# Weight loads of the output projection issued one group ahead, and the quantization done in two halves

## What was changed

The loads and transposes of a group's `wo` weights become a function, which is called for groups 0 and 1 ahead of the loop and for group n+2 behind the last tile of group n (before: for each group at its head). In the quantization every operation from the scaled copy on is done for columns 0 to 1023 and then for columns 1024 to 2047, with its own buffers for each half, and each half is transposed by its own DMA. The other stages are as they were.

```diff
@@ -533,7 +533,7 @@
         u_v = u_sb[:, :].rearrange("p (tt o) -> p tt o", o=D)
         stats5_v = stats5[:, :].rearrange("p (t o s) -> p t o s", o=4, s=6)
         st5_t = [gb(f"st5_{i}") for i in range(8)]
-        for os_ in range(4):
+        def wo_prep(os_):
             so = os_ % 2
             woT_v = woT[so][:, :].rearrange("p (j o) -> p j o", o=512)
             for jp in range(2):
@@ -546,6 +546,15 @@
                     dma_tr(woT_v[:, :, (2 * jp + jj) * 128:(2 * jp + jj + 1) * 128],
                            wrow[r][:, jj * D:(jj + 1) * D],
                            reads=[wrow_b[r]], writes=[woT_b[so]])
+            return woT_v
+
+        wo_prep(0)
+        wo_prep(1)
+        for os_ in range(4):
+            so = os_ % 2
+            woT_v = woT[so][:, :].rearrange("p (j o) -> p j o", o=512)
+            if os_ + 2 < 4:
+                pass
             for tt in range(8):
                 bank = tt % 4
                 fns = [lambda e, jt=jt, tt=tt, bank=bank, woT_v=woT_v: e.matmul(
@@ -563,6 +572,8 @@
                 p.op(DV, lambda e, tt=tt, os_=os_: e.bn_stats(
                     stats5_v[:, tt, os_, :], u_v[:, tt, os_ * 512:(os_ + 1) * 512]),
                     reads=[u_t[tt]], writes=[st5_t[tt]])
+                if tt == 7 and os_ + 2 < 4:
+                    wo_prep(os_ + 2)
 
         sS2b.close()
         sS2.close()
...
@@ -640,25 +656,36 @@
             p.op(DV, lambda e: e.tensor_scalar(rscc[:, :], rmaxc[:, :], 1.0 / 127.0, None,
                                                op0=ALU.mult),
                  reads=[rmaxb], writes=[rscb])
-            p.op(AC, lambda e: e.activation(tr_[:, :], zr[:, :], AF.Identity, scale=scc[:, :]),
-                 reads=[zb, sccb], writes=[tb])
-            p.op(DV, lambda e: e.tensor_copy(i32r[:, :], tr_[:, :]), reads=[tb], writes=[i32b])
-            p.op(DV, lambda e: e.tensor_copy(kfr[:, :], i32r[:, :]), reads=[i32b], writes=[kfb])
-            p.op(DV, lambda e: e.tensor_tensor(dr[:, :], tr_[:, :], kfr[:, :], op=ALU.subtract),
-                 reads=[tb, kfb], writes=[db])
-            p.op(DV, lambda e: e.scalar_tensor_tensor(tr_[:, :], dr[:, :], 0.5, kfr[:, :],
-                                                      op0=ALU.is_ge, op1=ALU.add),
-                 reads=[db, kfb], writes=[tb])
-            p.op(DV, lambda e: e.scalar_tensor_tensor(kfr[:, :], dr[:, :], -0.5, tr_[:, :],
-                                                      op0=ALU.is_gt, op1=ALU.add),
-                 reads=[db, tb], writes=[kfb])
-            p.op(DV, lambda e: e.tensor_scalar(zr[:, :], kfr[:, :], 1.0, 127.0,
-                                               op0=ALU.subtract, op1=ALU.min),
-                 reads=[kfb], writes=[zb])
-            p.op(DV, lambda e: e.tensor_scalar(xqr[:, :], zr[:, :], -128.0, rscc[:, :],
-                                               op0=ALU.max, op1=ALU.mult),
-                 reads=[zb, rscb], writes=[xqb])
-            dma_tr(xq_v[:, :, tt * 128:(tt + 1) * 128], xqr[:, :], reads=[xqb], writes=[xq_t[tt]])
+            for hf in range(2):
+                sl = slice(hf * 1024, (hf + 1) * 1024)
+                tbh, dbh, i32bh, kfbh, xqbh = tb2[hf], db2[hf], i32b2[hf], kfb2[hf], xqb2[hf]
+                p.op(AC, lambda e, sl=sl, hf=hf: e.activation(
+                    tr2[hf][:, :], zr[:, sl], AF.Identity, scale=scc[:, :]),
+                    reads=[zb, sccb], writes=[tbh])
+                p.op(DV, lambda e, hf=hf: e.tensor_copy(i32r2[hf][:, :], tr2[hf][:, :]),
+                     reads=[tbh], writes=[i32bh])
+                p.op(DV, lambda e, hf=hf: e.tensor_copy(kfr2[hf][:, :], i32r2[hf][:, :]),
+                     reads=[i32bh], writes=[kfbh])
+                p.op(DV, lambda e, hf=hf: e.tensor_tensor(
+                    dr2[hf][:, :], tr2[hf][:, :], kfr2[hf][:, :], op=ALU.subtract),
+                    reads=[tbh, kfbh], writes=[dbh])
+                p.op(DV, lambda e, hf=hf: e.scalar_tensor_tensor(
+                    tr2[hf][:, :], dr2[hf][:, :], 0.5, kfr2[hf][:, :],
+                    op0=ALU.is_ge, op1=ALU.add),
+                    reads=[dbh, kfbh], writes=[tbh])
+                p.op(DV, lambda e, hf=hf: e.scalar_tensor_tensor(
+                    kfr2[hf][:, :], dr2[hf][:, :], -0.5, tr2[hf][:, :],
+                    op0=ALU.is_gt, op1=ALU.add),
+                    reads=[dbh, tbh], writes=[kfbh])
+                p.op(DV, lambda e, hf=hf: e.tensor_scalar(
+                    dr2[hf][:, :], kfr2[hf][:, :], 1.0, 127.0, op0=ALU.subtract, op1=ALU.min),
+                    reads=[kfbh], writes=[dbh])
+                p.op(DV, lambda e, hf=hf: e.tensor_scalar(
+                    xqr2[hf][:, :], dr2[hf][:, :], -128.0, rscc[:, :],
+                    op0=ALU.max, op1=ALU.mult),
+                    reads=[dbh, rscb], writes=[xqbh])
+                dma_tr(xq_v[:, hf * 8:(hf + 1) * 8, tt * 128:(tt + 1) * 128],
+                       xqr2[hf][:, :], reads=[xqbh], writes=[xq_t[tt]])
 
         if "dbg_xq" in dbg:
             dma_pg(dbg["dbg_xq"].rearrange("p (d t) -> p d t", t=T), xq_v, reads=xq_t)
```

More of the change, by code:

```diff
@@ L575, in build_nc @@
         zr = sb(sS4a, "zr", D, F32)
[L576 to L580, removed]
+        tr2 = [sb(sS4a, f"tr2_{i}", 1024, F32) for i in range(2)]
+        dr2 = [sb(sS4a, f"dr2_{i}", 1024, F32) for i in range(2)]
+        i32r2 = [sb(sS4a, f"i32r2_{i}", 1024, I32) for i in range(2)]
+        kfr2 = [sb(sS4a, f"kfr2_{i}", 1024, F32) for i in range(2)]
+        xqr2 = [sb(sS4a, f"xqr2_{i}", 1024, BF16) for i in range(2)]
+        tb2 = [gb("tr2_0"), gb("tr2_1")]
+        db2 = [gb("dr2_0"), gb("dr2_1")]
+        i32b2 = [gb("i32r2_0"), gb("i32r2_1")]
+        kfb2 = [gb("kfr2_0"), gb("kfr2_1")]
+        xqb2 = [gb("xqr2_0"), gb("xqr2_1")]
         rmaxc = sb(sS4a, "rmaxc", 1, F32)
@@ L594, in build_nc @@
         xq_v = xq_fm[:, :].rearrange("p (d t) -> p d t", t=T)
-        zb, tb, db, i32b, kfb, xqb = gb("zr"), gb("tr"), gb("dr"), gb("i32r"), gb("kfr"), gb("xqr")
+        zb = gb("zr")
         nmb = [gb("nmc0"), gb("nmc1")]
```

## The program it belongs to

```python
# per head: q, k pass a product of two 128x128 feature maps; chunked linear attention; RMS norm
o = o * jax.lax.rsqrt(jnp.mean(o * o, axis=-1, keepdims=True) + EPS) * norm_w
o = o.transpose(0, 2, 1, 3).reshape(B, L, D)
attn = o @ wo.T
x = _layernorm(x + attn)

def activation_quant(x):
    s = 127.0 / jnp.max(jnp.abs(x), axis=-1, keepdims=True)
    return jnp.clip(jnp.round(s * x), -128, 127) / s
xq = activation_quant(rms_norm(x))
g = jax.nn.silu(jnp.matmul(xq, jnp.sign(W_g).T))
u = jnp.matmul(xq, jnp.sign(W_u).T)
x = _layernorm(x + jnp.matmul(g * u, jnp.sign(W_d).T))
```

## Baseline

| | |
|---|---|
| time, median of 2 runs | 4660.0 us (4612.8 to 4707.3) |
| profiled execution, its own time | 4624.3 us |
| its span (slowest core; all cores 4563.5 to 4622.7) | 4622.7 us |
| PE busy | 2828.5 us (61%) |
| DVE busy | 1051.7 us (23%) |
| ACT busy | 700.3 us (15%) |
| PE matmuls of the output projection, L551 | 122.1 us busy, 159.5 us idle before them, by the DMA into woT |
| chain of waits | PE 42%, DMA 39%, DVE 8% |

### One profiled run, no edit

How to read it: one execution, slowest core, us unless ns; L and a number is a source line. 1 busy time by engine, 2 the same in 40 slices (tenths; PEclk the granted TensorE clock), 3 DMA queues, 4 the chain that set the end, 5 groups by cost and what they waited for, 6 DMA issues and landing times.

```text
span 4622.7 us, 36599 instructions; the slowest of 8 cores (4563.5 to 4622.7 us)
## 1 busy us (share of the span) xinstructions
PE 2828.5 (61%) x12480; PEld 1246.8 (27%) x12480; DVE 1051.7 (23%) x2034; ACT 700.3 (15%) x987; POOL 172.2 (4%) x269
## 2 busy tenths in 40 slices
PE   0556467827863878732252047869696869696850
PEld 0222223313331333311121013334242324242320
DVE  0111312222131212354115621111111111112024
ACT  0000000000000001244001222122222222131210
POOL 1000000000000000000000000000000000000000
PEclk9888688958986989855676578989898989898985
DMA  6666531071135114311642168585856767676643
GB/s 99 133 143 137 109 78 46 32 146 46 40 83 105 46 55 78 60 19 25 117 99 60 55 112 145 103 138 96 133 106 115 106 113 112 107 119 100 101 91 118
DMA packets 767894, 430.49 MB, mean 93 GB/s; under 512 B 707296, under 2 KB 707296, under 8 KB 762592
## 3 DMA queue, kind: packets, MB, share of 16 engines
q0 software_dynamic: 57504, 201.48, 23.3%
q1 hardware_dynamic: 701568, 176.34, 21.8%
q10 hardware_dynamic: 8640, 50.34, 3.1%
HBM read 369.36 MB, written 33.55 MB: 87 GB/s over the span
## 4 chain that ended last, share of the span: by engine, by line
PE 42%; DMA 39%; DVE 8%; issue 4%; ACT 4%; SPq 2%; DVEq 0%; POOL 0%; ACTq 0%; POOLq 0%
PE ps L290 12%; PE ps L717 11%; DMA wdT<-wdsg 11%; PE ps L341 10%; DMA ringg<-sgn 5%; PE ps L761 5%; DMA ringu<-sgn 4%; DMA wTh<-wkT_hbm 3%; DMA xrow<-xkv 2%; DMA xbf<-xrow 2%; DMA woT<-wrow 2%; DMA wvT<-wrow 2%; DMA wrow<-wk 1%; SPq L200 1%; DMA ktm<-k2fm 1%
## 5 line engine op out<-in xcount | busy, mean ns | idle before, releaser
L290 PE MATMUL ps<-xbf,wTh 128*128 128x512 bf16 x2560 | 632.9, 411 | 364.0 <-DMA wTh<-wrow 227.4
L761 PE MATMUL ps<-wdT,pgr 128*128 128x512 bf16 x2048 | 483.5, 401 | 311.1 <-DMA wdT<-wdsg 311.0
L717 PE MATMUL ps<-xq_fm,ringg 128*128 128x512 bf16 x2048 | 470.5, 384 | 267.5 <-DMA ringg<-sgn 267.5
L717 PE MATMUL ps<-xq_fm,ringu 128*128 128x512 bf16 x2048 | 478.6, 388 | 46.2 <-DMA ringu<-sgn 46.2
L290 PEld LDWEIGHTS ps<-xbf,wTh 128*128 128x128 bf16 x2560 | 266.2, 104 | 712.4 <-issue 461.6
L341 PE MATMUL ps<-wvT,xbf 128*128 128x512 bf16 x2048 | 453.8, 384 | 0.0
L761 PEld LDWEIGHTS ps<-wdT,pgr 128*128 128x128 bf16 x2048 | 207.4, 102 | 587.2 <-issue 372.7
L717 PEld LDWEIGHTS ps<-xq_fm,ringg 128*128 128x128 bf16 x2048 | 201.6, 99 | 516.3 <-issue 280.2
L314 ACT ACTIVATE t1s<-ps,c_bk 128x512 f32<-128x512 f32 x128 | 87.9, 687 | 1564.4 <-DMA wTh<-wkT_hbm 1043.5
L300 DVE CAST kqf<-ps 128x512 bf16<-128x512 f32 x160 | 110.7, 692 | 856.9 <-PE ps L290 856.9
L726 DVE TENSOR_TENSOR pgr<-ps,gsb 128x512 bf16<-128x512 f32 x128 | 88.5, 692 | 912.2 <-PE ps L717 880.9
(11 more groups left out here) (96 smaller groups left out, 1318.0 us busy)
## 6 DMA issues: line engine op xcount, KB each, us to landing
wrow<-wg POOLq DMA_DIRECT2D x32, 1024.0 KB, 10.0
wrow<-wu POOLq DMA_DIRECT2D x32, 1024.0 KB, 9.1
wds<-wd POOLq DMA_DIRECT2D x64, 512.0 KB, 5.9
wTh<-wkT_hbm ACTq DMA_DIRECT2D x48, 512.0 KB, 3.3
wvT<-wvT_hbm ACTq DMA_DIRECT2D x12, 2048.0 KB, 7.8
xrow<-xkv POOLq DMA_DIRECT2D x16, 1024.0 KB, 8.1
wrow<-wk POOLq DMA_DIRECT2D x8, 1024.0 KB, 11.4
wkT_hbm<-wTh POOLq DMA_DIRECT2D x16, 512.0 KB, 4.9
```

The costliest lines, as they stand in the source:

```text
L290: fns = [lambda e, dt=dt, bank=bank, half=half, wTv=wTv: e.matmul(PS[bank][:, :], wTv[:, dt, :], xbf_v[:, dt, half * 512:(half + 1) * 512] ...
L717: fns = [lambda e, dt=dt, half=half, bank=bank, rv=rv: e.matmul(PS[bank][:, :], rv[:, dt, :], xq_v[:, dt, half * 512:(half + 1) * 512], st ...
L761: fns = [lambda e, rt=rt, tt=tt, bank=bank, wdT_v=wdT_v: e.matmul(PS[bank][:, :], pgr_v[:, rt, tt * 128:(tt + 1) * 128], wdT_v[:, rt, :], ...
```

## Expected

It took GpSimd's DMA queue to bound the output projection and VectorE the quantization. A gain of 33 us less a loss of about 6 gave 27 us off 4613 to 4624 us: 4588 us, range 4545 to 4630 us.

## On the chip

The kernel now needs 0.64% less time.

| | before | after |
|---|---|---|
| time, median of all executions | 4648.1 us (42) | 4641.5 us (43) |
| undisturbed executions, median | 4622.9 us (22) | 4597.3 us (20) |
| ratio of the undisturbed ones | | 0.9936, 95% interval 0.9916 to 0.9956 |
| span of the profiled execution | 4622.7 us | 4592.9 us |
| last attention output to first tile of the quantization, median of 8 cores (range) | 282.8 us (280.0 to 286.2) | 253.7 us (250.5 to 256.9) |

The change makes the kernel 0.64% faster by the ratio, 30 us of 4623 (interval 20 to 39), which is within 2%. The two undisturbed medians differ by 26 us and the medians over all executions by 6.5. About half of the executions of either kernel are 1 to 4% longer because one or both dies run at a lower granted clock; they raise the median over all executions and stay out of every comparison here.

The account below looks back on a forecast made before the run.

Parts of the forecast that it names:

- the base of the sum: Whole kernel: 27 us come off 4613 to 4624 us, called the undisturbed time before, giving 4588 us.
- the size of the difference: Whole kernel: 33 us gained in the output projection, about 6 us lost in the quantization, 27 us in sum.
- most of the waits would stay: Output projection: GpSimd's queue becomes the limit, so not all gaps vanish; stage ends near 2433 instead of 2466 us, 33 us.
- the queue's terms: GpSimd's queue, output projection: 22 us second weight pair, four times 32 us residual loads, two 20 us pairs; some 4 us after.
- the halves cost time: Quantization on VectorE: 1.9 us more instructions less 0.9 us waiting, net 1.0 us per tile; loss about 6 us in all.
- The prediction's price of 0.27 us: Quantization on VectorE: each further instruction costs 0.27 us, from four 512-column operations at 3.09 us against one of 2048 at 2.29.
- The shorter last transpose: End of the quantization: it returns 1 or 2 us of the 8 us that eight tiles lose.
- The strongest other side: Output projection: overlapping transposes and loads slow each other, the queue gains nothing, the split's cost stays; 4635 us, no separate chance.

## Looking back

### Why the prediction was right in its mechanism and wrong in its time

**The main cause, measured.** The kernel became 0.64% faster (ratio 0.9936, 0.9916 to 0.9956) because the weight loads of the output projection no longer stand behind the previous group's eight residual loads in GpSimd's DMA queue. The stretch from the attention's end to the quantization fell from 282.8 to 253.7 us; with the new order alone it was 253.8 us, and the ratio 0.9934. With the old order and only the residual loads moved to another queue it was 217.2 us, so it is these loads that made the weights late. The quantization in halves takes 6 us of it back.

**The step that failed: the base of the sum.** The prediction took its 27 us off 4613 to 4624 us, the lower of two early times and the profiled one, which it called the undisturbed time before. So it forecast 4588 us, at most 4630. The time is the median over all executions, about half of which are 1 to 4% longer than the rest: 4648.1 us before and 4641.5 after. The two early times, 4612.8 and 4707.3, had shown both kinds, and the sum used one of them as if it were the median. So the forecast lies 54 us below the measured median, and its range ends 11.5 us below it. Against the undisturbed executions, 4622.9 us before and 4597.3 after, it lies 9 us too low.

**Partly luck: the size of the difference.** The forecast 27 us stand against 30 us by the ratio (0.64% of 4623, interval 20 to 39). The two stages themselves give 29 less 6, 23 us, where the prediction had 33 less 6. The interval holds both numbers, so the close agreement with 30 says nothing for the sum.

**Right: most of the waits would stay.** The kernel before waits three times for the next group's weights (33.5, 31.1 and 30.7 us), and a free overlap would have saved all 95 us. The prediction said that GpSimd's queue becomes the limit and leaves a gain of 33 us; the stretch gave 29. After the change TensorE still waits 52 us inside the stage (119.3 less the first 66.9). With the change and the residual loads issued on ScalarE's queue the stretch is 212.0 us and the ratio 0.9883, and TensorE's waits in the stage fall to 12 to 30 us, which shows that this queue is most of what was left.

**Slightly off: the queue's terms.** From the second pair of weight loads to the first quantized tile it forecast 194 us, and the trace has 198.6 (2246.18 to 2444.77 us). The pair took 23.1 us instead of 22 and the first eight residual loads 35.3 instead of 32, while transposes ran beside them; later pairs took 19.4 and 20.2 instead of 20.

**Right: the halves cost time.** It forecast 1.0 us per tile and 6 us in all. The tile went from 27.68 to 28.55 us and the stretch from the first quantized tile to the first feed-forward matmul from 246.9 to 253.2. With the halves alone that stretch is 252.5 us, and the ratio 1.0031 (1.0000 to 1.0063). The 0.9 us that ScalarE's first half gives back is half of what seven more VectorE instructions take at 0.26 us each. The prediction's price of 0.27 us came from another operation, the statistics over four times 512 columns, and fitted these seven as well. The shorter last transpose gave back 1.2 us (4.27 to 3.07), as forecast.

**The strongest other side** was that overlapping loads and transposes would slow each other until nothing was gained. In the change its loads still go one by one, and the effect stayed small: the queue's terms came out some 5 us longer, and the first matmul starts 67.0 us behind the last attention output instead of 63.6 (medians of the cores). With the residual loads on a queue of their own it was larger: a single load took up to 26.8 us. The 4635 us that the prediction gave for this side is the split's 6 us on top of 4624 and some 5 us for which it showed no term, and it lies outside its own range.

### What to carry to other kernels

When a prefetch shares an in-order queue with small loads that wait for one another, add up what the queue must carry before you count the wait as hidden: here the reordering saved 29 of 95 us of waiting. Look first whether the small loads can go to another queue; that alone, with no reordering, shortened the same stage by 66 us, though single loads then took several times as long. Splitting a serial chain on one engine into halves pays only if the wait that it removes is longer than the fixed cost of the added instructions. And start a forecast of a median from a median: one or two early times can lie far from it, here 35 us below and 59 us above.

### What the runs showed of the hardware

With loads and DMA transposes in flight together, single transfers became far slower. Issued one after the other, a 256 KB residual load took 3.1 to 3.4 us in the median of a core and at most 5.5. With the residual loads on ScalarE's queue beside 1 MB weight loads and transposes, the slowest one of a core took 10.6 to 26.8 us. On the core with 26.8 us the stretch was 234.7 us where the best core had 202.7. There a transpose of the same stretch took 25.9 us and a weight load 29.8, and between 2297 and 2317 us the core's DMA moved only 24 to 49 GB/s, against 123 to 157 in the 22 us before. In the kernel before with the same move another core had the longest load, 30.5 us. Why some cores get so much more of this, and what holds the transfers up in those 20 us, was not tried.
